# Decoder kernel: the next group's recurrence in 32 units inside the attention and expert stages, attentions in one chain, PSUM divided anew

**Profile.** One profiled execution on the slowest core, in us unless ns is written; L12 is line 12 of the kernel. 1 busy time (PEld: TensorE's weight loads), 2 busy tenths in 40 slices (PEclk: granted clock), 3 DMA queues, 4 the chain that ended last, 5 costly groups with the idle time before them and its releaser, 6 DMA issues.

```text
span 995.5 us, 15973 instructions
## 1 busy us (share of the span) xinstructions
PE 808.8 (81%) x4408; PEld 444.4 (45%) x4408; DVE 724.9 (73%) x1714; ACT 518.0 (52%) x2194; POOL 373.0 (37%) x263
## 2 busy tenths in 40 slices
PE   6665999799676699799776689979977769779975
PEld 2222555466332365456433345546632336455642
DVE  1998565589899474578999847458889966666781
ACT  3532664488542284378743156528864317327861
POOL 1475404333275231354165521324417534134410
PEclk9699899699998699899988879969999869889995
DMA  5221000001021000000112100000102100000000
GB/s 206 75 80 32 7 2 2 1 1 49 22 75 46 21 2 2 1 1 1 49 54 64 33 13 1 2 1 1 41 13 75 48 11 2 1 1 1 1 2 11
DMA packets 12175, 26.15 MB, mean 26 GB/s; under 512 B 1520, under 2 KB 1904, under 8 KB 11952
## 3 DMA queue, kind: packets, MB, share of 16 engines
q1 hardware_dynamic: 12080, 25.04, 7.8%
HBM read 23.86 MB, written 1.18 MB: 25 GB/s over the span
## 4 chain that ended last, share of the span: by engine, by line
PE 51%; DVE 28%; issue 13%; ACT 4%; POOL 2%; DVEq 1%; ACTq 0%; POOLq 0%
PE ps L500 13%; DVE h L996 10%; PE ps L511 6%; DVE d_bx L988 5%; PE ps L524 4%; PE ps L592 3%; PE ps L354 2%; PE ps L629 2%; PE ps L423 2%; PE ps L420 2%; PE ps L483 2%; ACT prob L792 2%; DVE prob_T L1063 2%; PE ps L422 1%; PE ps L540 1%
## 5 line engine op out<-in xcount | busy, mean ns | idle before, releaser
L792 ACT ACTIVATE prob<-ps,n_max 128x120 f32<-128x120 f32 (+1 forms) x768 | 268.9, 387 | 28.7 <-DVE n_max L1055 28.7
L1256 POOL TENSOR_TENSOR k_exp<-k_T,const_w 128x960 f32<-128x960 f32 (+1 forms) x92 | 169.9, 1867 | 263.0 <-ACT k_T L744 187.1
L500 PE MATMUL ps<-k_exp,q_T 128*128 128x480 f32 (+1 forms) x384 | 212.0, 638 | 15.7 <-ACT q_T L752 8.7
L1245 POOL TENSOR_TENSOR hc<-h,c_s 128x512 f32<-128x512 f32 x124 | 157.2, 1270 | 168.1 <-DVE h L996 167.5
L1055 DVE TENSOR_REDUCE n_max<-ps 128x4 f32<-128x480 f32 (+1 forms) x192 | 127.8, 665 | 99.1 <-PE ps L500 97.4
L792 ACT ACTIVATION_READ_ACCUMULATOR prob<-ps,n_max 128x1 f32 x768 | 176.9, 230 | 0.0
L730 ACT ACTIVATE ps<-dt,neg_a 128x508 f32<-128x508 f32 x128 | 87.7, 687 | 138.1 <-DVE h L996 137.4
L996 DVE TENSOR_TENSOR_SCAN h<-ps,d_bx 128x512 f32<-128x512 f32 x128 | 154.4, 1214 | 0.0
L432 PE MATMUL ps<-hc,const_w 128*128 128x512 f32 x248 | 133.8, 663 | 13.2 <-POOL hc L1245 13.1
L511 PEld LDWEIGHTS ps<-const_w,prob 128*120 128x120 f32 (+1 forms) x768 | 90.0, 140 | 115.5 <-ACT prob L792 66.4
L1063 DVE COPY prob_T<-ps 120x512 f32<-120x512 f32 (+1 forms) x192 | 130.8, 681 | 10.0 <-PE ps L524 4.8
(11 more groups left out here) (140 smaller groups left out, 1045.2 us busy)
## 6 DMA issues: line engine op xcount, KB each, us to landing
c_s<-c_rows SPq DMA_DIRECT2D x64, 256.0 KB, 3.2
rest_w<-rest_w_dram SPq DMA_DIRECT2D x1, 2888.0 KB, 11.5
x_pad<-x_pad_dram SPq DMA_DIRECT2D x4, 262.0 KB, 3.1
x<-x_tok_dram SPq DMA_DIRECT2D x4, 256.0 KB, 2.7
out_dram<-x SPq DMA_DIRECT2D x4, 256.0 KB, 2.1
mamba_w<-mamba_w_dram SPq DMA_DIRECT2D x1, 818.0 KB, 4.6
u<-conv_rep_dram SPq DMA_DIRECT2D x1, 512.0 KB, 5.5
ctx_T<-ctx_T_dram SPq DMA_DIRECT2D x4, 120.0 KB, 2.5
```

Source lines behind the costliest of these rows:

```text
L500: nc.tensor.matmul(S[k % NS][:, 0:HQ * keys], q_T[:, s * LEN:(s + 1) * LEN], k_exp[s % 2][:, q * HQ:(q + 1) * HQ, 0:keys], start=True, sto ...
L792: ex = nc.scalar.activation(prob[k % NP][:, h_, 0:keys], S[k % NS][:, h_ * keys:(h_ + 1) * keys], ACT.Exp, bias=n_max[k % NP][:, h_:h_ + 1 ...
L1245: nc.gpsimd.tensor_tensor(hc[i % (2 * NM)][:, :], h[n % NM][:, j, :], c_s[n % NCS][:, :], ALU.mult).then_inc(m_hc, 1)
L1256: nc.gpsimd.tensor_tensor(*masked_k(s, half, 2, ATTN[a]["keys"]), ALU.mult).then_inc(at[a, "km"], 1)
```

**Old kernel.**

| what | value |
|---|---|
| median of 3 runs | 995.25 us (993.26 to 995.47) |
| the profiled execution: time, span | 997.29 us, 995.5 us |
| mean granted TensorE clock | 0.894 of full |
| busy PE / DVE / ACT / POOL | 808.8 / 724.9 / 518.0 / 373.0 us |
| chain that ended last | PE 51%, DVE 28%, issue 13%, ACT 4% |

**Task.**

```python
x = ln(x + mamba(x))            # scan over time: h = exp(dt*A)*h + dt*B*xconv, y = sum_n h*C; 256 channels x 16 states
x = ln(x + cross_attn(x, ctx))  # x0: 16 heads of 8, 120 keys
x = ln(x + moe(x))              # 8 experts, top 2, and 2 shared tiles, relu squared
x = ln(x + self_attn(x))        # s1: 128 keys, with its own residual
x = ln(x + cross_attn(x, ctx))  # x1
x = ln(x + ffn(x))              # 4 tiles of 128, fp8 / fp16 rounding
# the scan, one step in time:
h = dA * h + dBx;  y = einsum('bdn,bn->bd', h, C_t)
```

**Patch.**

- The chains become: x0 of group 0 alone; then, each period, s1 and x1 of the group and x0 of the next group in one chain of 48 steps; in the last period s1 and x1.
- The recurrence of the next group becomes 32 units of 512 tokens, the 16 states of one half and then those of the other. A unit is one scan. Nine units (-1 to 7) lie at the end of the chain a period earlier, fifteen in the experts, the rest at the first steps of the chain. The period for the last group's recurrence has no early units behind it.
- The convolution, the projections and softplus of the group after the next lie in the middle of the chain (steps 18 to 39), the feed-forward at steps 38 to 47.
- Decays go to SBUF instead of PSUM; the product of u and B is written over B in PSUM. B is spread, and C's row fetched, once for each unit, so 32 times a group instead of 16. All 32 products with C are done on GpSimd and added on PE.
- PSUM: 5 banks for the chain and the experts (scores 2, transposes 1, projections 1, outputs 1), 3 for the recurrence and the feed-forward (B 2, y 1).

```diff
+CHAINS = {
+    FIRST: [("x0", 0)],
+    BODY: [("s1", 0), ("x1", 0), ("x0", 1)],
+    NO_PRE: [("s1", 0), ("x1", 0), ("x0", 1)],
+    LAST: [("s1", 0), ("x1", 0)],
+}
+EARLY = {-1: 45, 0: 46, 1: 47, 2: 48, 3: 49, 4: 50, 5: 51, 6: 52, 7: 53}
+MOE_SLOT = len(EARLY) - 1
+MOE_END = MOE_SLOT + 15
+CHAIN_SLOTS = dict(zip(range(MOE_END, LAST_SLOT + 1), (0, 1, 2, 4, 5, 6, 8, 9, 10, 11, 12, 13, 14, 15)))
...
-        S = [ps[:, i, :] for i in (4, 5, 0)]
-        PT, MS = ps[:, 6, :], ps[:, 7, :]
-        PTS = [PT, MS]
-        O = [ps[:, 2, :], ps[:, 3, :]]
+        S = [ps[:, i, :] for i in (0, 1)]
+        PT, P, O = (ps[:, i, :] for i in (2, 3, 4))
+        R, MY = [ps[:, i, :] for i in (5, 6)], ps[:, 7, :]
...
+            def spread_b(g, i):
...
+                if i >= NX:
+                    pe.wait_ge(m_h, g * UNITS + i - NX + 1)
+                n = i % STATE
+                nc.tensor.matmul(R[i % NX], sel[:, n:n + 1].to_broadcast([PARTS * 2 * STATE, 128]), bc[:, :],
+                                 start=True, stop=True).then_inc(m_bb, 1)
...
+            def slot(g, i, before=None):          # on PE
+                if i + 1 < UNITS:
+                    spread_b(g, i + 1)
+                if i == -1:
+                    if before is not None:
+                        pe.wait_ge(q_added, before + 1)
+                    skip(g, 0)
+                y = i - 3 if i - 3 < STATE else i - 4
+                if 0 <= i - 3 < STATE or STATE <= i - 4 < UNITS:
+                    if y == STATE:
+                        skip(g, 1)
+                    add_y(g, y)
...
+            def slot(g, i):                       # on DVE
+                if i == STATE + 3:
+                    gated(g, 0)
+                if 0 <= i < UNITS:
+                    scan(g, i)
+                if i + 1 < UNITS:
+                    input_of(g, i + 1)
...
                 for k in range(last_step(kind) + 1):   # on PE
...
                     if k + NS - 1 < steps:
                         scores(k + NS - 1)
+                    i = slot_at(k, kind)
+                    if i is not None:
+                        slot(g + 1, i)
+                    for i in early_slots(k, kind):
...
                     if k < steps:
                         transposes(k)
...
-            with pe.Fori(0, GROUPS - 1) as g:
-                group(g, g + 1)
-            group(GROUPS - 1)
+            attention(FIRST, 0)
+            with pe.Fori(0, GROUPS - 2) as g:
+                experts(g, BODY)
+                attention(BODY, g)
+            experts(GROUPS - 2, NO_PRE)
+            attention(NO_PRE, GROUPS - 2)
+            experts(GROUPS - 1, LAST)
+            attention(LAST, GROUPS - 1)
```

More of the change, by code:

```diff
@@ L274, in to_project, with last_projected, last_turned, end_of @@
         def to_project(k, chain):
[L276 to L282, removed]
+            i = PROJECT.get(k)
+            return i if i is not None and i < SG * len(chain) else None
+        def last_projected(k, chain):
+            return max([0] + [i for at_k, i in PROJECT.items() if at_k < k and i < SG * len(chain)])
+        def last_turned(k, chain):
+            done = [i for i in range(SG * len(chain)) if i * QUADS + TURN_X <= k]
+            return done[-1] if done else None
         def km_count(chain, g, i, half):
-            first = int(i < SG and chain[0] != "x0")
-            return g * (2 * SG - first) + 2 * (i % SG) + half + 1 - first
+            a, off = chain[i // SG]
+            first = int(a == "s1")
+            return (g + off) * (2 * SG - first) + 2 * (i % SG) + half + 1 - first
         def pair_count(g, p):
             return g * PAIRS + p + 1
+        def end_of(chain):
+            return STEPS * len(chain) + TURN_X - QUADS
+        def slot_at(k, kind):
+            if kind in (BODY, NO_PRE):
+                for i, at_k in CHAIN_SLOTS.items():
+                    if at_k == k:
+                        return i
+            return None
+        def early_slots(k, kind):
+            shift = {BODY: 0, FIRST: 2 * STEPS}.get(kind)
+            return [i for i, at_k in EARLY.items() if shift is not None and at_k == k + shift]
+        def pre_of(kind):
+            return {FIRST: PRE_FIRST, BODY: PRE_BODY}.get(kind)
+        def ffn_of(kind):
+            return {BODY: FFN, NO_PRE: FFN, LAST: FFN_LAST}.get(kind)
+        def last_step(kind):
+            f = ffn_of(kind)
+            return max(end_of(CHAINS[kind]), f["norm"] if f else 0)
         block = ctx.enter_context(nc.Block())
@@ L299, in store_c, with fetch_c, inputs, period @@
                 eng.dma_start(c_rows, bc_raw[STATE:2 * STATE, :]).then_inc(c_out, 16)
[L301 to L307, removed]
+            def fetch_c(g, units):
+                for i in units:
+                    if i == 0:
+                        eng.wait_ge(c_out, g * 16 + 16)
+                    else:
+                        if i >= NCS:
+                            eng.wait_ge(m_hc, g * UNITS + i - NCS + 1)
+                    n = i % STATE
+                    eng.dma_start(c_s[i % NCS][:, :], c_rows[n:n + 1, :].to_broadcast([128, TOK])).then_inc(c_in[i % NCS], 16)
+            early = MOE_SLOT
+            def inputs(g):
+                eng.wait_ge(x_ready[0], g * SG)
+                eng.dma_start(xs[0][:, :, :], x_tok_d[g]).then_inc(x_tok_in, 16)
+            def period(g, kind):
+                if kind != LAST:
+                    inputs(g + 1)
+                if kind == BODY:
+                    eng.wait_ge(m_z, (g + 2) * 2)
+                    eng.dma_start(x_pad[:, :, :], x_pad_d[g + 2]).then_inc(x_pad_in, 16)
+                if kind != LAST:
+                    fetch_c(g + 1, range(early, UNITS))
+                    eng.wait_ge(at["x1", "qkv"], g * SG + SG)
+                    eng.dma_start(ctx_T[:, :], ctx_d[g + 1]).then_inc(ctx_in, 16)
+                if kind == BODY:
+                    store_c(g + 2)
+                    fetch_c(g + 2, range(0, early))
+                eng.wait_ge(x_ready[5], g + 1)
+                eng.dma_start(out_d[g], xs[6][:, :, :]).then_inc(out_done, 16)
+                eng.wait_ge(out_done, g * 16 + 16)
+                eng.sem_inc(out_free, 1)
             eng.dma_start(mamba_w[:, :], mamba_d).then_inc(mamba_in, 16)
@@ L319, in _ @@
             store_c(0)
[L320 to L336, removed]
+            eng.wait_ge(m_z, 2)
+            eng.dma_start(x_pad[:, :, :], x_pad_d[1]).then_inc(x_pad_in, 16)
+            fetch_c(0, range(UNITS))
+            store_c(1)
+            fetch_c(1, range(0, early))
+            with eng.Fori(0, GROUPS - 2) as g:
+                period(g, BODY)
+            period(GROUPS - 2, NO_PRE)
+            period(GROUPS - 1, LAST)
         @block.tensor
@@ L555, in attention @@
-                for p in range(1, PAIRS):
-                    turn_pair(before, g, p)
+                if kind != FIRST:
+                    turn_pair(2, g, 0)
+                project(0, -1)
+                if kind != FIRST:
+                    turn_pair(2, g, 1)
                 for k in range(NS - 1):
                     scores(k)
-                for k in range(steps + TURN_X - QUADS + 1):
-                    for delay, work in ((TURN_R, transpose_r), (PROJECT_O, out_proj), (TURN_X, transpose_seq)):
-                        i = due(k, delay, chain)
-                        if i is not None:
-                            work(i)
+                for k in range(last_step(kind) + 1):
+                    i = due(k, TURN_R, chain)
+                    if i is not None:
+                        transpose_r(i)
+                    i = due(k, PROJECT_O, chain)
+                    if i is not None:
+                        out_proj(i)
+                    i = due(k, TURN_X, chain)
+                    if i is not None:
+                        transpose_seq(i, k)
@@ L573, in attention, with experts @@
                         values(i)
-                    if following is not None and chain == ["x0"]:
-                        for i in CONV_TAPS.get(k - steps, ()):
-                            conv(following, i)
-                    if following is not None and chain != ["x0"]:
-                        for n in range(len(SPREAD)):
-                            if SPREAD[n] == k - steps:
-                                spread_bc(following, n)
-            def experts(g, following=None):
+                    if kind in (BODY, NO_PRE):
+                        tail(g + 1, k)
+                    if kind == BODY:
+                        pre(g + 2, k, PRE_BODY)
+                    if kind == FIRST:
+                        pre(1, k, PRE_FIRST)
+                    if ffn_of(kind) is not None:
+                        feed_forward(g, k, ffn_of(kind))
+            def experts(g, kind):
                 w1 = [W("w1_shared")[:, i * 128:(i + 1) * 128] for i in range(SHARED)] + \
@@ L619, in experts @@
                 mm.then_inc(f_o, 1)
-                hidden(NE)
+                hidden(3)
```

(235 more changed lines are left out.)

730 lines of the change are left out of this document (362 added, 368 removed).

**Predicted.** Merged periods were taken as bounded by engine sums, PE first, at 220 us. Recurrence 100, first attention 73, two periods 440, third 190 and last stages 151 summed to 954 us; predicted 955, 8 in 10 between 905 and 1008.

**After the run.** Slower: a run takes 29.3% more time than it did.

The changed kernel takes 1301.26 us (median of 4 runs, 1280.8 to 1312.27) against 995.36 us. The ratio is 1.2928 times the time before, 95% interval 1.2803 to 1.3052, and the loss 292 us. The profiled execution's span is 1291.8 us. The work hardly grew (DVE 737.6 us busy after 724.9, ACT 528.8 after 518.0); PE's busy time did (923.0 after 808.8), while its share of the span fell from 81% to 71%.

What follows compares the result with a forecast made beforehand.

Steps and rivals of the forecast that it cites:

- A merged period is bounded by the engines' sums: Full merged period: busy sums PE 197.4, DVE 180.3, ACT 127.2 us; 7 us more PE work gives floor 204, taken as 220.
- Steps with a unit are bound by DVE at 3.7 us: Merged chain: the 22 steps or drain slots with a unit are DVE-bound at about 3.7 us; mid-chain stays with PE.
- The last stages: Kernel's end: last experts, attentions and feed-forward take 146 us as before, plus some 5 us for fewer banks.
- The first recurrence: Kernel's start: group 0's recurrence stays exposed, taking 100 us.
- the first attention: After group 0's recurrence: 48 us plus the next group's projections and nine early units, about 73 us.
- the last full period: Third merged period: without projections and early units it takes 190 us, against 220 for each of the two before.
- Strongest way to slower: Attention steps: fewer banks lock PE, DVE and ACT together, 0.35 us for each of 192 steps, 67 us; about 1020 us; slower 0.20.
- Merging saves time: Whole kernel: a full merged period takes 220 us where a repeating group took 237; chance of faster 0.76.

**Why the prediction was wrong.**

The forecast was faster, 955 us in a range of 905 to 1008; the kernel took 1287 us (the median of all four runs is 1301 us), 29% more. The main cause is a loop between PE and DVE that the new division of PSUM closed. In an attention step DVE took the maxima of the next step's scores ahead of the copy of the last step's transposed probabilities. With two score banks instead of three, those scores are issued only after the last transposes; with one transpose bank instead of two, the next transposes wait for that copy. Every step then runs transposes, scores, maxima and copy one after the other, 4.3 us in the last chain against 2.1 us before. With the copy put ahead of the maxima and nothing else touched, the changed kernel took 1055.9 us instead of 1287.2: 231 us of the 292 us lost.

Point by point:

- *A merged period is bounded by the engines' sums, PE 197 to 204 us, so 220 us, with nothing in it for fewer banks.* This is the step that failed. The sums are a lower bound and no more; the three periods took 289, 300 and 300 us. A sum over engines holds only while buffers let the engines run apart, and this change took those buffers away. In the first period's chain PE was busy 169 of 232 us, DVE 126, ACT 109: no engine was the limit, the chain of waits was. The sum had PE's work right: with the copy put first PE was busy 204 and 202 us in the two full periods. Even then these periods took 248 and 241 us, more than the 237 us of an unmerged one.
- *Steps with a unit are bound by DVE at 3.7 us, the rest by PE.* The steps without any unit were hit as well: the last chain, which has none, went from 66 to 137 us. So units crowding DVE weren't the main cause.
- *The last stages 146 us and some 5 for fewer banks.* They took 198 us. The 5 us, the only time that the sum held for fewer banks, were a guess; no row stood behind them. The first recurrence, forecast at 100 us, took 109; the first attention, forecast at 73, took 96; and the last full period, forecast at 190, took 300.
- *Strongest way to slower: the banks put PE, DVE and ACT in lockstep, 0.35 us a step, 67 us in all.* The mechanism was right in the main, and was left out of the sum: the two reductions in banks did put PE and DVE in lockstep. The single output bank had no part in it, and ACT was beside the loop. The size was wrong by a factor of seven. The kernel before with just two score banks and one transpose bank, all else kept, took 1458 us: 463 us over 192 steps, 2.4 us a step. Most of it could have been worked out ahead of time. Following which instruction stands in front of which on PE and DVE gives transposes, scores, maxima and copy in series. By the page before that is 121.0/192 + 212.0/192 + 0.67 + 0.68 = 3.1 us a step, against 2.0: an estimate of 1.1 us a step, over 200 us in all, to which handovers and a lower clock came.
- *Merging saves time.* True, but less than the banks cost. With both kernels on five banks for the chain and with the copy ahead of the maxima, the unmerged one took 1141 us and the merged one 1056 us, 85 us less. Against that, those banks cost 146 us in the same order. The forecast's own saving was 40 us.

How the banks' cost splits, from kernels made of the one before: one transpose bank alone 29 us; two score banks alone 179 us; both 463 us; both with the copy first 146 us; a single output bank besides, nothing (1141.2 against 1142.0 us). 255 us of the 463 exist only with both taken, and moving one DVE instruction removes 316. So the old order cost time outside that pairing as well: with two score banks and both transpose banks, and the copy still behind the maxima, the kernel took 1174.6 us, 33 us more than with one transpose bank and the copy first.

A second effect fed on the first. In the loop PE stood idle between its pieces, and the granted clock fell: 0.75 of full in the last chain, with PE busy 91 of 137 us, against 0.99 before, with PE busy 64 of 66 us. 1.2 and 2.4 GHz are its two levels. Within the loop one step's scores took 1.92 us at the lower (granted clock 0.50) and the next step's 1.02 us at the higher (1.00). With the same 4480 matmuls PE was busy 923.0 us with the loop and 841.9 us without, so 81 us more of busy time for the same work, part of which lies in the loop's path; no run separates the clock's share from the waits'. The Trainium skill (TensorE: Matmul & The Clock Gate, "What's actually happening") says that the lower clock is the default and activity lifts it; the trace agrees, at 0.75 beside 0.99.

What two score banks cost by themselves isn't fully settled. Part of it is the old order (33 us or more, as above). For the rest the waits point to the next chain out, transposes, scores, maxima and exponentials over two steps: with two score banks alone ACT waited 196.6 us for maxima, before 28.7 us, and the transposes 235.9 us for exponentials, before 72.1 us. No run tests that chain. No run gave the third score bank back in the merged kernel, so it isn't known whether the merge would then beat 995 us.

**What to carry to other kernels.**

Count banks as part of the schedule: before taking a buffer from a pipelined loop, write down each engine's order in one step and look for a wait that is passed on through an instruction which doesn't need it. The Trainium skill (Perfetto Trace Analysis, "Matmuls") advises rotating matmul groups through different PSUM banks so that their evacuation overlaps the next group; the runs here agree: the kernel before took 995 us with five banks for scores and transposes, and with three it took 1458 us, or 1142 us with the copy ahead of the maxima. Where banks are short, first put the instruction that frees one ahead of the instruction that waits for a new result: here that was worth 231 us in the changed kernel and 316 us in the one before with three banks. What the order is worth with all five banks no run here shows.

**What the runs showed that was not expected.**

- Two reductions in buffering that cost 29 and 179 us alone cost 463 us together.
- With the copy ahead of the maxima, one transpose bank (1142.0 us) did better than two with the copy behind them (1174.6 us), both with two score banks.
- A single bank for the attention's outputs, transposed reciprocals and projections, shared by consecutive sequences, cost nothing (1141.18 us against 1142.01).
- Where the engines waited on each other at every step, TensorE's clock fell as well: mean 0.746 of full in the slowest kernel against 0.894 before, where a scores matmul took 855 ns in the mean instead of 638.
